# A new order on five engines in a two-layer attention and gating kernel, and output stores issued by ScalarE

## What was changed

The order of the steps changes on TensorE, ScalarE, VectorE, GpSimd and SyncE. The weight map is summed right after the row transform and added up by VectorE before the nyquist column. ScalarE squares the gated tile and takes the softmax before the row results, and takes the squares of the next tile before the spectrum. It takes the next tile's tanh before the roots. The mean additions are spread over the four squares, and each store of a quarter is issued by ScalarE behind them. The constant moves to another bank. Map rows come in by 4 DMAs for each map instead of 8. Calls `mm`, `wait_ge` and the semaphores are as before.

```diff
                                 + [f"d{k}" for k in range(4)] + ["root0", "root1", "gsum", "fm"])
         vector_spectrum = steps("vector_spectrum", ["nyq"] + [f"d{k}" for k in range(4)] + ["sum0", "sum1"])
-        tensor_back = steps("tensor_back", ["gsum", "wmap", "fmap"] + [f"arg{q}" for q in range(4)])
+        tensor_back = steps("tensor_back", ["wmap", "gsum", "fmap"] + [f"arg{q}" for q in range(4)])
         vector_back = steps("vector_back", ["wmap", "fmap", "mean"] + [f"mul{q}" for q in range(4)])
         scalar_back = steps("scalar_back", [f"sig{q}" for q in range(4)] + [f"mean{q}" for q in range(4)])
...
             def map_out(i, m):
                 sp.wait_ge(vector_back.sem, vector_back.at(i, ("wmap", "fmap")[m]))
+                sp.dma_start(map_turn[m].rearrange("h g p w -> (h g) (p w)"), MAP[:, m]).then_inc(map_stored, 16)
+
+            def map_in(i, m):
+
                 if m == 0:
                     sp.wait_ge(scalar_spectrum.sem, scalar_spectrum.at(i, "gsum"))
-                sp.dma_start(map_turn[m].rearrange("h g p w -> (h g) (p w)"), MAP[:, m]).then_inc(map_stored, 16)
-
-            def map_in(i, m):
-
                 sp.wait_ge(map_stored, 16 * (2 * i + 1 + m))
                 for j in range(4):
                     r = 32 * j + NG * (1 + m)
-                    for p in range(2):
-                        sp.dma_start(ROWS[r:r + NG, p, :].rearrange("g (h w) -> g h w", w=W),
-                                     map_turn[m, 8 * j:8 * j + 8, :, p].rearrange("h g w -> g h w")).then_inc(mapl, 16)
-
-            def store_quarter(i, q):
-
-                sp.wait_ge(scalar_back.sem, scalar_back.at(i, f"mean{q}"))
-                r = ARG_ROWS[q]
-                sp.dma_start(out_tiles[i][:, r * 1024:(r + 1) * 1024], SIG[r]).then_inc(stored[r], 16)
+                    sp.dma_start(ROWS[r:r + NG].rearrange("g p (h w) -> g p h w", w=W),
+                                 map_turn[m, 8 * j:8 * j + 8].rearrange("h g p w -> g p h w")).then_inc(mapl, 16)
             def period(i, u, load=True):
...
                     load_low(i + 2, u)
                     load_x(i + 2)
-                for m in range(2):
-                    map_out(i, m)
-                    map_in(i, m)
-                for q in range(4):
-                    store_quarter(i, q)
+                map_out(i, 0)
+                map_in(i, 0)
+                map_out(i, 1)
+                map_in(i, 1)
             for u in range(2):
...
                 if begun(i - 1):
                     pool.wait_ge(vector_front.sem, vector_front.at(i - 1, "cat"))
+                if not first:
+                    pool.wait_ge(vector_gate.sem, vector_gate.at(i - 1, "gvar"))
+                    pool.tensor_tensor(SM[:, 6:7], SM[:, 4:5], POWER, op=ALU.pow).then_inc(pool_gate.done("rstd"), 1)
                 rows = X[u].rearrange("p (k h s w) -> p k h s w", k=2, s=2, w=64)
                 for s in range(2):
...
                     pool.tensor_tensor(TR[:, 1024 * s:1024 * s + 1024].rearrange("p (h w) -> p h w", w=64), rows[:, 0, :, s],
                                        rows[:, 1, :, s], op=ALU.add).then_inc(pool_front.done(f"half{s}"), 1)
-                if not first:
-                    pool.wait_ge(vector_gate.sem, vector_gate.at(i - 1, "gvar"))
-                    pool.tensor_tensor(SM[:, 6:7], SM[:, 4:5], POWER, op=ALU.pow).then_inc(pool_gate.done("rstd"), 1)
                 n = 1024
                 for k in range(5):
...
                 act.activation(SM[:, 12:13], SM[:, 9:10], ACT.Exp, bias=SM[:, 10:11]).then_inc(scalar_gate.done("expcol"), 1)
-            def turned(i):
+            def turned(i, before=None):
                 for k, (c0, n) in enumerate(TURN_FILLS):
...
                                    src[:, :, :, 0:P].rearrange("p a h (q e) -> p a h q e", e=2),
                                    ACT.Copy).then_inc(scalar_turn.done(f"a{k}"), 1)
+                    if k == 2 and before is not None:
+                        frequencies(before)
                 edge = bank[2][:, TURN + P:2 * TURN].rearrange("p (t g) -> p t g", g=NG)
                 act.activation(TP[0:64, :, 33, :], edge[64:128, :], ACT.Copy).then_inc(scalar_turn.done("pad0"), 1)
...
                     act.activation(SQ[k % 2].rearrange("p j r n k -> p (j r n k)"), pair[k % 2][:, :],
                                    ACT.Square).then_inc(scalar_spectrum.done(f"d{k}"), 1)
-                    if k == 1:
-                        if begun(i - 1):
-                            add_mean(i - 1, 1 - u, 0)
-                        if new:
-                            front(i + 1, 1 - u)
+                    if begun(i - 1):
+                        if k:
+                            store_quarter(i - 1, k - 1)
+                        add_mean(i - 1, 1 - u, k)
+                if begun(i - 1):
+                    store_quarter(i - 1, 3)
+                if new:
+                    gate(i + 1, 1 - u)
                 root(i, 0)
                 root(i, 1)
...
                                scale=0.5).then_inc(scalar_back.done(f"mean{q}"), 1)
+            def store_quarter(i, q):
+
+                act.wait_ge(scalar_back.sem, scalar_back.at(i, f"mean{q}"))
+                r = ARG_ROWS[q]
+                act.dma_start(out_tiles[i][:, r * 1024:(r + 1) * 1024], SIG[r]).then_inc(stored[r], 16)
+
             def period(i, u, new=True):
-                rows_done(i, 0)
-                rows_done(i, 1)
                 gate_stats(i)
-                rows_done(i, 2)
                 gate_softmax(i)
-                rows_done(i, 3)
+                for k in range(4):
+                    rows_done(i, k)
+                if new:
+                    front(i + 1, 1 - u)
                 spectrum(i, u, new)
                 group_sums(i)
-                if begun(i - 1):
-                    for q in range(1, 4):
-                        add_mean(i - 1, 1 - u, q)
-                frequencies(i)
                 if new:
-                    gate(i + 1, 1 - u)
-                    turned(i + 1)
+                    turned(i + 1, i)
+                else:
+                    frequencies(i)
                 back(i)
...
             for q in range(4):
                 add_mean(NT - 1, 1, q)
+                store_quarter(NT - 1, q)
...
                 return rows[:, top::-1, 1, :] if top == 15 else rows[:, top:top - 16:-1, 1, :]
-            def add_low(i, u):
-                dve.wait_ge(x_landed, 16 * (i + 1))
-                if begun(i - 2):
-                    dve.wait_ge(vector_back.sem, vector_back.at(i - 2, "mul3"))
-                for q in range(4):
+            def add_low(i, u, qs=range(4)):
+                if 0 in qs:
+                    dve.wait_ge(x_landed, 16 * (i + 1))
+                    if begun(i - 2):
+                        dve.wait_ge(vector_back.sem, vector_back.at(i - 2, "mul3"))
+                for q in qs:
                     dve.wait_ge(tensor_front.sem, tensor_front.at(i, f"up{q}"))
...
             def constant(i):
                 dve.wait_ge(tensor_gate.sem, tensor_gate.at(i, "const"))
-                dve.tensor_tensor(SM[:, 19:20], bank[7][:, 66:67], wts0[:, :], op=ALU.add).then_inc(vector_gate.done("kcon"), 1)
+                dve.tensor_tensor(SM[:, 19:20], bank[6][:, 128:129], wts0[:, :], op=ALU.add).then_inc(vector_gate.done("kcon"), 1)
             def nyquist(i):
...
             def period(i, u, new=True):
                 if new:
-                    add_low(i + 1, 1 - u)
+                    add_low(i + 1, 1 - u, range(2))
                 weights(i)
                 if new:
+                    add_low(i + 1, 1 - u, range(2, 4))
                     sums(i + 1, 1 - u)
+                constant(i)
+                weight_map(i)
                 nyquist(i)
-                for k in range(4):
-                    squares(i, k)
-                constant(i)
+                squares(i, 0)
+                squares(i, 1)
                 if new:
                     variance(i + 1, 1 - u)
                     normalise(i + 1, 1 - u)
+                    gate_input(i + 1, 1 - u)
+                squares(i, 2)
+                squares(i, 3)
+                if new:
+                    filter_mean(i + 1, 1 - u)
                 frequency_sum(i, 0)
                 frequency_sum(i, 1)
                 if new:
-                    gate_input(i + 1, 1 - u)
-                    filter_mean(i + 1, 1 - u)
-                if new:
                     gate_columns(i + 1, 1 - u)
-                weight_map(i)
+                frequency_map(i)
                 if new:
                     logits(i + 1)
-                frequency_map(i)
-                if new:
                     gate_rows(i + 1, 1 - u)
                     gate_small(i + 1)
...
                 pe.wait_ge(scalar_front.sem, scalar_front.at(i, "sq"))
                 if begun(i - 1):
-                    pe.wait_ge(vector_gate.sem, vector_gate.at(i - 1, "kcon"))
```

(25 more changed lines are left out.)

## The computation

```python
x = x + attention(gn(x))                      # layer 0, low resolution, then resize
gx = gn(x).reshape(groups, 32, 64, 64)        # layer 1
cat = concat(gx.mean(3), gx.mean(2))          # row and column means
gate = sigmoid(w1 @ cat + b1)                 # one for rows, one for columns
x1 = instance_norm(gx * gate_rows * gate_cols) * gn_gamma + gn_beta
x2 = w_pw @ depthwise3x3(gx) + b_pw
fm = abs(rfft2(gx)).mean(-1)                  # 64 x 64 FFT of each channel
freq = resize(fm, 64, 64) * w_fp.sum(1) + b_fp
s1, s2 = softmax(mean(x1)), softmax(mean(x2)) # over the 32 channels
weights = (s1 . x2) + (s2 . x1) + freq        # two maps summed, then freq per channel
x = x + gx * sigmoid(weights)
```

## Baseline

| | |
|---|---|
| median of 3 runs | 10031.42 us |
| profiled execution | 10030.84 us, span 10029.0 us |
| busy over the span | PE 73%, PEld 59%, DVE 64%, ACT 53%, POOL 15% |
| busy from 6000 to 6250 us | PE 186.74, DVE 163.31, ACT 149.92, POOL 45.52 us |
| granted TensorE clock, same stretch | 0.81 |
| wait of the argument matmuls for `map_turn`, same stretch | 36.1 us in 4 times |
| idle of POOL L489 before DVE L974, same stretch | 164.8 us |
| wait of the statistics matmul (PE L1362) for DVE L1100, same stretch | 16.0 us in 4 times |

### One profiled run, no edit

One profiled execution on the slowest core, in us unless ns is written; L12 is line 12 of the kernel. 1 busy time (PEld: TensorE's weight loads), 2 busy tenths in 40 slices (PEclk: granted clock), 3 DMA queues, 4 the chain that ended last, 5 costly groups with the idle time before them and its releaser, 6 DMA issues.

```text
span 10029.0 us, 134895 instructions
## 1 busy us (share of the span) xinstructions
PE 7337.9 (73%) x43910; PEld 5872.6 (59%) x43910; DVE 6407.0 (64%) x8715; ACT 5365.1 (53%) x6631; POOL 1457.8 (15%) x1194
## 2 busy tenths in 40 slices
PE   5777777767777777777777777777777777777776
PEld 3555544446666666666666666666666666666665
DVE  6656666476666666666666666666666666666665
ACT  4333333025655555556555655555555656565555
POOL 0000000031111111111111111111111111111111
PEclk7666666688788887788888888888788888878887
DMA  6333433142222222222222222222222222222221
GB/s 247 147 134 134 157 145 134 32 119 78 78 83 82 84 78 78 78 78 78 78 78 80 78 81 83 85 80 78 78 78 78 78 78 80 78 78 84 83 82 67
DMA packets 561527, 928.81 MB, mean 93 GB/s; under 512 B 427504, under 2 KB 461264, under 8 KB 528720
## 3 DMA queue, kind: packets, MB, share of 16 engines
q1 hardware_dynamic: 561376, 928.26, 26.2%
q0 software_dynamic: 112, 0.05, 0.0%
HBM read 614.67 MB, written 313.52 MB: 93 GB/s over the span
## 4 chain that ended last, share of the span: by engine, by line
issue 59%; DVE 19%; PE 12%; POOL 4%; ACT 4%; DVEq 0%; DMA 0%; SPq 0%; ACTq 0%; POOLq 0%
DVE arena L979 5%; POOL arena L489 3%; DVE arena L1118 3%; DVE arena L762 3%; PE pair L1220 3%; PE pair L1262 2%; DVE arena L1090 2%; PE pair L1266 2%; ACT arena L631 1%; PE pair L1252 1%; PE pair L1241 1%; ACT arena L647 1%; PE pair L1225 1%; DVE arena L805 1%; ACT L631 1%
## 5 line engine op out<-in xcount | busy, mean ns | idle before, releaser
L1485 PE MATMUL pair<-arena,argw 32*128 32x512 f32 x2048 | 697.3, 1116 | 1154.0 <-DMA arena<-map_turn 1154.0
L1142 DVE SCALAR_TENSOR_TENSOR arena<-arena 128x1024 f32<-128x1024 f32 x512 | 623.7, 1280 | 1370.4 <-ACT arena L677 1370.4
L489 POOL TENSOR_TENSOR arena<-arena 128x1024 f32<-128x1024 f32 x256 | 603.1, 2356 | 5240.9 <-DVE arena L974 5240.9
L1404 PEld LDWEIGHTS pair<-dft_row,arena 128*128 128x128 f32 x8192 | 1158.8, 226 | 197.5 <-ACT arena L677 186.7
L1404 PE MATMUL pair<-dft_row,arena 128*128 128x128 f32 x8192 | 1241.5, 315 | 1.6 <-ACT arena L620 1.5
L677 ACT ACTIVATE arena<-pair,half 128x1024 f32<-128x1024 f32 x512 | 542.4, 1112 | 1282.0 <-PE pair L1485 1282.0
L1378 PE MATMUL pair<-turn,arena 128*128 128x164 f32 x8192 | 1227.0, 306 | 0.0
L1378 PEld LDWEIGHTS pair<-turn,arena 128*128 128x128 f32 x8192 | 1151.8, 190 | 0.0
L1434 PE MATMUL pair<-arena,dft_col 64*128 64x256 f32 (+1 forms) x8192 | 1118.1, 439 | 0.0
L1485 PEld LDWEIGHTS pair<-arena,argw 32*128 32x128 f32 x2048 | 228.0, 313 | 1453.6 <-DMA arena<-map_turn 1185.7
L1434 PEld LDWEIGHTS pair<-arena,dft_col 64*128 64x128 f32 x8192 | 941.3, 224 | 130.6
(11 more groups left out here) (215 smaller groups left out, 11826.1 us busy)
## 6 DMA issues: line engine op xcount, KB each, us to landing
arena<-in_x SPq DMA_DIRECT2D x256, 2048.0 KB, 7.7
out<-arena SPq DMA_DIRECT2D x512, 512.0 KB, 2.9
arena<-low SPq DMA_DIRECT2D x768, 68.0 KB, 2.5
arena<-map_turn SPq DMA_DIRECT2D x2048, 8.0 KB
low<-arena SPq DMA_DIRECT2D x96, 256.0 KB, 2.8
map_turn<-arena SPq DMA_DIRECT2D x256, 64.0 KB, 1.6
arena<-in_w_qkv_t SPq DMA_DIRECT2D x1, 3072.0 KB, 12.2
low<-arena SPq DMA_DIRECT2D x96, 32.0 KB, 2.7
```

Source lines behind the costliest of these rows:

```text
L489: pool.tensor_tensor(TR[:, 1024 * s:1024 * s + 1024].rearrange("p (h w) -> p h w", w=64), rows[:, 0, :, s], rows[:, 1, :, s], op=ALU.add). ...
L1142: dve.scalar_tensor_tensor(SIG[r].rearrange("p (h w) -> p h w", w=64), SIG[r].rearrange("p (h w) -> p h w", w=64), PAR[u][:, 9:10], natura ...
L1404: ins = mm(bank[2 + 2 * (k % 2) + c // 4][:, (c % 4) * P:(c % 4 + 1) * P], data, dft_row[:, :], start=True, stop=True)
L1485: ins = mm(bank[2 * ARG_PAIRS[q] + e][:, :], argw[s, :], ROWS[s, q // 2, :], start=True, stop=True)
```

## Timing with the edit

Faster: a run takes 9.4% less time than it did.

The changed kernel takes 9079.19 us (median of 4 runs, 9055.29 to 9098.06) against 10021.64 us (the median of the three runs above and one more of the kernel before), a ratio of 0.9057 with a 95% interval of 0.9029 to 0.9085. That is 942 us less, or 7.4 us for each of 127 periods. The forecast was 9330 us, 5.5 us a period, with a range down to 9130 us: the direction was right, and the gain was larger than the range allowed.

A forecast was written before the change was run, and what follows sets the result against it. Bound: a loop through all engines, its plainest wait the maps' way to DRAM and back. Maps gain 7.8 us, 2.3 comes back: 5.5 us a tile, 700 us over 127 periods, 10031 to 9330 us; 8 in 10 between 9130 and 9600.

The forecast's parts named there:

- Step that failed 1: Maps' way to DRAM: map 0 leaves some 20 us earlier, so only map 1's way is left; leg 13.1 to about 5.3 us.
- 1 us off the path: ScalarE's list: issuing the four output stores there costs it perhaps 1 us, off the path.
- Step 2: Frequency map, behind sigmoid, table loads, roots, group copy and turned fills: 2 to 3 us later in the period.
- The weight map's 6.21 us: TensorE: now ahead of the column transforms, but leaving the place ahead of the frequency map, where it had waited 4 us.
- slower case: Next tile's add 2 waits on VectorE, TensorE stalls, roots wait for sigmoid: 8.5 us lost, not 2.3; 10120 us; slower 0.04.
- Step 3: Map 1's way, store to argument matmuls: 4 loads for 8 about halve 2.68 us of issue; 5.7 us becomes 4.8.
- Step 4: ScalarE's table loads: two counted before the roots, none behind the argument matmuls; no separate size given.

## Afterwards

### Why the prediction was right in its direction and too small in its gain

**The main cause.** The kernel sends two small maps to DRAM and back, and the argument matmuls need both. Before, map 0 left only when map 1 was almost ready, so that both trips stood on the path: from the frequency map's copy to the arguments 12.54 us, now 6.50 us. Two edits are needed for it together. With the weight map summed early and nothing else, the kernel took 10002.57 us (ratio 0.9981); with the stores on ScalarE and nothing else 9759.49 us; with both in the old kernel 9164.9 us, which is 866 of the 942 us gained, and there the leg from the copy to the arguments is 6.00 us. In the changed kernel with map 0 held back until the frequency map was there the time was 9581.84 us, and with only the stores put back on SyncE 9465.31 us. The rest of the new order brought the last 86 us: it saved time up to the frequency map's copy and gave most of it back behind it (see the sum).

**Where the two join** is SyncE's fixed list: stores, low loads, x load, map 0. It stood at the last store until ScalarE's last mean addition, however early the map was ready. Then the 2 MB x load went out right ahead of the map's 64 KB store, in the same queue. That store took 4.17 us to land in the kernel before, 3.7 us behind the load, and 7.2 and 7.5 us right behind it (weight map early with the stores on SyncE, in the old and in the new order); without that load in flight it took 1.5 to 1.6 us. The Trainium skill, page "DMA: Bandwidth & Descriptors", section "Queues, rings and completion order", says that on each DMA engine the descriptors of one ring are consumed in order, though a later one may finish its write before an earlier one. It also says that an engine which has work from several queue rows takes turns between them, a packet at a time. The trace agrees as far as it goes: in one queue the small store landed as late as the large load, which takes 7.7 us by its median. No run here sent the two at once in different queues, and none kept the stores on SyncE with the map's store ahead of the x load, so the shares of the stop in the list and of the x load aren't parted.

**Step that failed 1: "map 0 forward by some 20 us".** It came true (6031.86 against a copy at 6052.35), but the prediction gave the stores on ScalarE no share in it and had them cost 1 us off the path. Putting them back on SyncE costs 386 us, 3.0 us a period: map 0's store then leaves 14 us behind its addition.

**Step 2, the term that broke the range: the frequency map "2 to 3 us later in the period".** The prediction followed the map on TensorE and named only what stands ahead of it there and on ScalarE, nothing of VectorE's list. TensorE does finish it later, by about what was forecast: 41.22 us behind the row transform for 37.69 (6052.31 for 6019.38 in the lines below; 40.86 for 37.60 in the mean of the periods from 2500 to 8500 us). But its way to DRAM starts with VectorE's copy, and in the kernel before the finished map waited 5.9 us for that: VectorE first multiplied the next tile by its column gates (L1061, 4.43 us) and added up map 0.

```profile
6018.28 1.10 PE L1463 MATMUL pair<-arena,resize 128*128 128x64 f32 x8 [0.22 <-ACT arena L667]
...
6020.30 4.43 DVE L1061 TENSOR_TENSOR arena<-arena 128x4096 f32<-128x4096 f32 x1
...
6025.24 0.29 DVE L1124 COPY arena<-pair 128x128 f32<-128x128 f32 x1
```

In the changed kernel the same multiplication (L1063) is over before TensorE is ready, VectorE waits 2.25 us, and the copy follows at once:

```profile
6045.67 4.43 DVE L1063 TENSOR_TENSOR arena<-arena 128x4096 f32<-128x4096 f32 x1
...
6051.31 1.00 PE L1467 MATMUL pair<-arena,resize 128*128 128x64 f32 x8
...
6052.35 0.29 DVE L1126 COPY arena<-pair 128x128 f32<-128x128 f32 x1 [2.25 <-PE pair L1467]
```

So the copy comes 2.3 us earlier, 41.26 for 43.55 us behind the row transform (2.6 us in the mean, 40.89 for 43.46), and 2.3 us of loss in the forecast became 2.3 us of gain. The two edits alone don't do it: with them the copy stood at 44.24 us, and the finished map still waited 4.95 us for VectorE. So this term needs the rest of the new order. The multiplication starts 3.8 us earlier in the mean (34.74 for 38.52 us). Before, it began 3.1 us behind VectorE's sums of the roots (6017.21 to 6020.30) and waited for ScalarE's tanh; now the gate's input and the tanh stand ahead of them, and it follows 0.25 us behind (6045.42 to 6045.67). No run moved one of these steps alone, so their shares stay open.

The weight map's 6.21 us, which the forecast put on the column path, were no such loss. The 30 instructions take 3.57 us at the new place in the period shown. At the old place they had filled time in which TensorE would have waited for VectorE: with the two edits alone its wait for the sum of the roots grew from 0.61 to 6.68 us.

The granted clock of 2500 to 8500 us is 0.81 before (first line) and 0.85 after (second); the columns are span, length, and busy time of PE, PEld, DVE, ACT and POOL, then clock, DMA share and GB/s:

```profile
2500.00:8500.00 6000.00, 4449.65 (x29848) 3720.12 (x29844) 3884.60 (x5474) 3572.61 (x4397) 1053.99 (x876) 0.81 0.23 80
```

```profile
2500.00:8500.00 6000.00, 4846.43 (x33937) 3996.01 (x33936) 4324.47 (x6215) 4007.94 (x4989) 1293.31 (x999) 0.85 0.25 90
```

The prediction's slower case rested on TensorE waiting for VectorE between the next tile's up-samplings. That wait is real, 11.9 us in 5 periods and 2.4 us at most, ahead of the fourth of them, but the copy comes earlier all the same.

**Step 3: "4 loads for 8, issue about halved", 4.8 us for map 1.** Four loads of 16 KB took 2.59 us of issue, eight of 8 KB 2.68 us: one costs 0.61 us, one of half the size 0.31. After the issue they also landed later: 2.0 us from its end to the arguments (6056.81 to 6058.85) for 1.4 us before. From the copy to the arguments it was 6.50 us, where the prediction had 5.3. The other part of the miss is in the sum itself: it took 13.1 us for the leg before, counted from map 0's addition, while the new leg starts at the frequency map's copy, from which it was 12.54 us. So the maps gained 6.0 us where 7.8 were expected.

**Step 4, missing: the tanh table.** The prediction counted table loads ahead of the roots, but none behind the arguments. The tanh for the next gate now stands ahead of the roots, so the table that it needs is gone when the sigmoid's tanh comes. Its load of 1.28 us stands behind the wait for the arguments, and the stretch from the arguments to the next row transform grew from 5.38 to 6.66 us by just that. The Trainium skill, page "ScalarE: Activation LUTs", section "What ACT_TABLE_LOAD costs", gives 1283 ns for a load, and the trace agrees; the drain that it adds of 1380 ns didn't show there. With the table brought in while the maps travel, and with the old 8 loads, the time fell to 8721.16 us.

**The sum.** In the periods shown: -6.0 for the maps, -2.3 for the copy, +1.3 for the table, -7.0 us together. By the means of the periods it is -6.0, -2.6 and +1.2, together -7.4 us, and by the medians 942 / 127 = 7.4 us. The forecast had -7.8 and +2.3, -5.5 us. The errors partly cancelled: by the means the copy's term was off by 4.9 us one way, the maps and the table by 3.0 us the other. That the forecast missed by only 1.9 us a period is in part luck.

What else was in the new order brought only 86 us over the two edits alone (9164.9 to 9079.19), because its earlier copy (41.26 for 44.24 us) was nearly all given back from the copy to the next row transform (6.50 + 6.66 for 6.00 + 4.43 us): by the table, by the loads, and by the argument matmuls, which hardly wait with the two edits alone and then take 2.08 us for 12 instructions, and 3.78 us behind the 4 us of waiting in the changed kernel.

### What to carry to other kernels

A DMA queue is an engine with a fixed list: before you count an early result as early on its way, read what stands ahead of its store in that list, and what that waits for. Two edits that lift the same wait from two sides are worth nothing or little one by one and most of the gain together, so try them together before either is dropped. When a result is made on one engine and fetched by another, look which of the two is last: one that comes later from its maker can still leave earlier, if it had waited for the engine that fetches it. And when an order is changed on ScalarE, follow which table is loaded at each wait; a load that ran while the engine was idle can land behind the wait.

### What the runs showed of the hardware that was not expected

- A DMA's issue grew with its size where it came in small pieces: 0.61 us for one of 16 KB and 0.31 us for one of 8 KB, both in pieces of 256 B. Half as many DMAs saved 0.1 us of 2.7. The 2 MB x load took 0.35 us to issue, so bytes alone don't set it; pieces and the shape of the access were not varied apart.
- A 64 KB store issued 0.5 us behind a 2 MB load in the same queue landed after 7.2 to 7.5 us, and without that load in flight after 1.5 to 1.6 us.
- TensorE's waits cost twice. In the kernel before it has no matmul from 6029 us until the argument matmuls at 6037.78. The granted clock is 1.00 in the stretch of 6031 to 6033 us and 0.50, the lower of its two levels (1.2 of 2.4 GHz), in that of 6035 to 6038 (lines below; columns as in the clock lines above). In the changed kernel 12 of the argument matmuls take 3.78 us behind a wait of 4.04 us, at a clock of 0.50 (6058 to 6063); with the two edits alone they take 2.08 us behind a wait of 0.48 us, at 1.00 (6046 to 6048.5). The 30 weight map instructions took 6.21 us behind a wait of 3.99 us, at 0.57 (6010 to 6017), and 3.57 us in the changed kernel at 1.00 (6025 to 6029).

```profile
6031.00:6033.00 2.00, 0.00 (x0) 0.00 (x0) 0.00 (x0) 0.00 (x0) 0.00 (x0) 1.00 0.12 29
...
6035.00:6038.00 3.00, 0.22 (x4) 0.22 (x6) 0.00 (x0) 0.00 (x0) 0.00 (x0) 0.50 0.08 18
```
